# First cross attention of a fused block: values in column halves, VectorE looks, ScalarE copies, units spread

### What does this kernel compute?

```python
q = (layernorm(x) @ Wq + bq).heads(16)        # 64 queries, head size 32
k = (ctx @ Wk + bk).heads(16)                 # 512 keys, from 384 columns
v = (ctx @ Wv + bv).heads(16)
attn = clip(q @ k.T * scale, -1e4, 1e4)
attn = softmax(attn)
attn = where(any(isnan(attn)), 1 / Nkv, attn) # over all 16 samples
x = x + (attn @ v) @ Wo + bo
```

### Which lines change?

- `weighted_values`: a step's four matmuls, each 128 rows of probabilities (two heads times 64 queries) by 66 columns of values (two heads), of which half of the results are not used, become eight: each head's 64 columns of `probsT` stationary, its own 33 columns of values moving, output rows 64e to 64e+63. `take_outputs` multiplies both heads in one instruction.
- All 14 NaN looks are made by VectorE in seven pairs, at steps 0, 1, 3, 5, 6, 8, 10, and ahead of the clamp of that step.
- All 16 copies of transposed probabilities are made by ScalarE.
- Units 6 to 15 stand beside steps 0, 1, 3 to 9 and 11 (before: 0 to 9) and in another order; the second sample's context is split in three parts at steps 1 and 2, not at once.
- The uniform output (for a NaN) is computed by fp32r matmuls on high and low parts, all at step 10.
- Loads: `x`, `wq` ahead of others; `wo` behind the second piece of `wqkv`; `wout` after 8 scores, `wpj` after 16 scores.
- Filler matmuls (`keep_warm`): 24 for 9 at the start; 1 for 2 in steps 13 to 15; two new pairs behind them.

```diff
 RING = 6
-BY_VECTOR = (0, 6, 10)
 VW = DH + 1
-BY_SCALAR = 10
-NANS = B * PAIRS + RESTS - len(BY_VECTOR)
+NANS = B * PAIRS + RESTS // 2
...
-    UNITS = [(kind, b, u) for b in range(B) for kind in ("keys", "values") for u in range(DC)]
-    BESIDE = {0: [6], 1: [7], **{n: [n + 6] for n in range(2, 10)}}
-    SEEN_BESIDE_BY_ACT = {1: (2,), 2: (3,), 3: (4,), 4: (5,), 6: (8,), 7: (9,), 8: (12,), 9: (13,)}
-    SEEN_BESIDE_BY_DVE = {0: 0, 6: 6, 8: 10}
+    UNITS = [(kind, 0, u) for kind in ("keys", "values") for u in range(DC)]
+    UNITS += [("values", 1, 0), ("keys", 1, 0), ("values", 1, 1), ("values", 1, 2), ("keys", 1, 1), ("values", 1, 3), ("keys", 1, 2), ("keys", 1, 3)]
+    BESIDE = {0: 6, 1: 7, 3: 8, 4: 9, 5: 10, 6: 11, 7: 12, 8: 13, 9: 14, 11: 15}
+    SEEN_BESIDE = {0: 0, 1: 2, 3: 4, 5: 6, 6: 8, 8: 10, 10: 12}
+    SPLIT_BESIDE = {1: (0,), 2: (1, 2)}
...
-        pairs_before = sum(i >= v for v in BY_VECTOR)
-        if any(i in (v, v + 1) for v in BY_VECTOR):
-            return seen_by_dve, pairs_before
-        return seen_by_act, i + 1 - 2 * pairs_before
-    def turned_copied(n):
-        return (copied_by_dve, n + 1) if n < BY_SCALAR else (copied_by_act, n + 1 - BY_SCALAR)
+        return rest_seen, i // 2 + 1
+    def buffer(i):
+        return rest[(i + 2) % RING]
...
             sp.dma_start(ctx_raw[0][:, c, :], a["ctx"][:, 0, c, :]).then_inc(ctx0_loaded[c], DMA)
-        for i in (1, 2):
-            sp.dma_start(wk_raw[:, :, WK_PARTS[i]], a["wk"][:, :, WK_PARTS[i]]).then_inc(wk_loaded[i], DMA)
+        sp.dma_start(wk_raw[:, :, WK_PARTS[1]], a["wk"][:, :, WK_PARTS[1]]).then_inc(wk_loaded[1], DMA)
         sp.dma_start(resid[:], a["x"]).then_inc(x_loaded, DMA)
+        sp.dma_start(wk_raw[:, :, WK_PARTS[2]], a["wk"][:, :, WK_PARTS[2]]).then_inc(wk_loaded[2], DMA)
         sp.dma_start(col_biases[:], a["col_biases"]).then_inc(cols_loaded, DMA)
+        sp.dma_start(wq[:], a["wq"]).then_inc(wq_loaded, DMA)
         sp.dma_start(wv_raw[:], a["wv"]).then_inc(wv_loaded, DMA)
-        sp.dma_start(wq[:], a["wq"]).then_inc(wq_loaded, DMA)
         sp.dma_start(ctx_raw[1][:], a["ctx"][:, 1]).then_inc(ctx1_loaded, DMA)
...
-            sp.dma_start(rest[(i + 2) % RING][:], a["rest"][:, i * REST:(i + 1) * REST]).then_inc(rest_loaded[(i + 2) % RING], DMA)
-            if i == 8:
-                sp.dma_start(wo[:], a["wo"]).then_inc(wo_loaded, DMA)
+            sp.dma_start(buffer(i)[:], a["rest"][:, i * REST:(i + 1) * REST]).then_inc(rest_loaded[(i + 2) % RING], DMA)
...
             sp.wait_ge(*seen(last))
-            if last > 10:
-                sp.wait_ge(*seen(11))
             sp.dma_start(wqkv[:, piece], a["wqkv"][:, piece]).then_inc(wqkv_loaded[piece], DMA)
-        sp.wait_ge(q_ready, 1)
+            if piece == PIECES[1]:
+                sp.dma_start(wo[:], a["wo"]).then_inc(wo_loaded, DMA)
...
+        sp.wait_ge(scores_ready, PAIRS)
+        sp.dma_start(wout[:], a["wout"]).then_inc(wout_loaded, DMA)
         sp.wait_ge(scores_ready, B * PAIRS)
-        sp.dma_start(wout[:], a["wout"]).then_inc(wout_loaded, DMA)
+        sp.wait_ge(uniform_turned, 1)
+        for i in range(4):
+            sp.dma_start(wpj_raw[:, 4 * i:4 * i + 4, 0:D], a["wpj"][:, 4 * i:4 * i + 4, :]).then_inc(wpj_loaded[i], DMA)
         sp.wait_ge(piece_ready, 2)
         sp.dma_start(bfc_raw[:], a["b_fc"]).then_inc(bfc_loaded, DMA)
-        for i in range(4):
-            sp.dma_start(wpj_raw[:, 4 * i:4 * i + 4, 0:D], a["wpj"][:, 4 * i:4 * i + 4, :]).then_inc(wpj_loaded[i], DMA)
...
     def _(act):
-        def see_rest(i):
-            k = seen(i)[1]
-            act.wait_ge(rest_loaded[(i + 2) % RING], (i // RING + 1) * DMA)
-            act.activation(rest[(i + 2) % RING][:], rest[(i + 2) % RING][:], ACT.Copy, scale=0.0,
-                           accum_out=nansum[:, B * PAIRS + k - 1:B * PAIRS + k]).then_inc(seen_by_act, 1)
...
         unit(0)
+        take_norm(0)
         unit(1)
-        take_norm(0)
         unit(2)
...
         unit(4)
-        act.wait_ge(ctx1_loaded, DMA)
-        for c in range(CC):
-            act.activation(cth[1][:, c, :], ctx_raw[1][:, c, :], ACT.Copy, accum_out=ctxsum[:, c, 1:2]).then_inc(ctx_high, 1)
         def copy_turned(n):
             act.wait_ge(turned, n + 1)
-            act.wait_ge(pv_ready, n - 1)
-            act.copy(probsT[n % 2][:], T_ps[n % 2][:]).then_inc(copied_by_act, 1)
+            if n >= 2:
+                act.wait_ge(pv_ready, n - 1)
+            act.copy(probsT[n % 2][:], T_ps[n % 2][:]).then_inc(probs_copied, 1)
+        def high_context(c):
+            act.activation(cth[1][:, c, :], ctx_raw[1][:, c, :], ACT.Copy, accum_out=ctxsum[:, c, 1:2]).then_inc(ctx_high, 1)
         unit(5)
+        act.wait_ge(ctx1_loaded, DMA)
         for n in range(B * PAIRS):
             exponentials(n)
-            if n > BY_SCALAR:
+            if n >= 1:
                 copy_turned(n - 1)
-            for w in BESIDE.get(n, ()):
-                unit(w)
-            for i in SEEN_BESIDE_BY_ACT.get(n, ()):
-                see_rest(i)
+            if n in BESIDE:
+                unit(BESIDE[n])
+            for c in SPLIT_BESIDE.get(n, ()):
+                high_context(c)
         copy_turned(B * PAIRS - 1)
...
-            first, second = rest[(i + 2) % RING], rest[(i + 3) % RING]
-            k = seen(i)[1]
+            first, second = buffer(i), buffer(i + 1)
             for n in (i, i + 1):
                 dve.wait_ge(rest_loaded[(n + 2) % RING], (n // RING + 1) * DMA)
-            at_k = NANS - len(BY_VECTOR) + k - 1
-            dve.scalar_tensor_tensor(first[:], first[:], 0.0, second[:], ALU.mult, ALU.mult, accum_out=nansum[:, at_k:at_k + 1]).then_inc(seen_by_dve, 1)
+            at_k = B * PAIRS + i // 2
+            dve.scalar_tensor_tensor(first[:], first[:], 0.0, second[:], ALU.mult, ALU.mult, accum_out=nansum[:, at_k:at_k + 1]).then_inc(rest_seen, 1)
...
-        def copy_turned(n):
-            dve.wait_ge(turned, n + 1)
-            if n >= 2:
-                dve.wait_ge(pv_ready, n - 1)
-            dve.tensor_copy(probsT[n % 2][:], T_ps[n % 2][:]).then_inc(copied_by_dve, 1)
...
             dve.wait_ge(pv_ready, 4 * g + 4)
-            o = O_ps[g % 2][:, 0:8 * VW].rearrange("p (j e d) -> p j e d", j=4, e=2)
-            dve.reciprocal(rsum[:], o[:, :, 0, DH]).then_inc(sum_inverted, 1)
+            o = O_ps[g % 2][:, 0:4 * VW].rearrange("p (j d) -> p j d", j=4)
+            dve.reciprocal(rsum[:], o[:, :, DH]).then_inc(sum_inverted, 1)
             dve.wait_ge(sum_inverted, g + 1)
-            for e in range(2):
-                rows = slice(64 * e, 64 * e + 64)
-                dst = outs[rows, b, half * P:(half + 1) * P].rearrange("p (h e) -> p h e", h=4)
-                dve.tensor_tensor(dst, o[rows, :, e, 0:DH], rsum[rows].unsqueeze(2).to_broadcast((64, 4, DH)), ALU.mult).then_inc(out_taken, 1)
+            dst = outs[:, b, half * P:(half + 1) * P].rearrange("p (h e) -> p h e", h=4)
+            dve.tensor_tensor(dst, o[:, :, 0:DH], rsum[:].unsqueeze(2).to_broadcast((P, 4, DH)), ALU.mult).then_inc(out_taken, 1)
...
                 maximum(n + 1)
-            if 0 < n <= BY_SCALAR:
-                copy_turned(n - 1)
+            if n in SEEN_BESIDE:
+                see_rest(SEEN_BESIDE[n])
             clamp(n)
-            for w in BESIDE.get(n, ()):
-                unit(w)
-            if n == 0:
-                dve.wait_ge(ctx_high, 2 * CC)
-                low(ctl[1][:], ctx_raw[1][:], cth[1][:], ctx_low)
+            for c in SPLIT_BESIDE.get(n, ()):
+                dve.wait_ge(ctx_high, CC + c + 1)
+                low(ctl[1][:, c, :], ctx_raw[1][:, c, :], cth[1][:, c, :], ctx_low)
+            if n in BESIDE:
+                unit(BESIDE[n])
+            if n == 4:
                 dve.tensor_scalar(ctxmean[:], ctxsum[:], 1.0 / S, None, ALU.mult).then_inc(mean_ready, 1)
-            if n in SEEN_BESIDE_BY_DVE:
-                see_rest(SEEN_BESIDE_BY_DVE[n])
+                dve.wait_ge(mean_ready, 1)
+                dve.tensor_copy(mean_parts[:, :, 0, :], ctxmean[:]).then_inc(mean_ready, 1)
+                dve.wait_ge(mean_ready, 2)
+                low(mean_parts[:, :, 1, :], ctxmean[:], mean_parts[:, :, 0, :], mean_ready)
+                dve.wait_ge(ident_ready, 2)
+                dve.tensor_tensor(both_parts[:], ident[0:2 * B, 0:B], ident[0:2 * B, B:2 * B], ALU.add).then_inc(mean_ready, 1)
             if n % 4 == 2 and n > 4:
...
                 dve.wait_ge(uniform_summed, 1)
-                dve.tensor_copy(uniform_rows[:], U[0][0:B, :]).then_inc(uniform_copied, 1)
+                dve.tensor_copy(uniform_rows[:], U[0][0:2 * B, :]).then_inc(uniform_copied, 1)
             if n == 14:
...
         dve.wait_ge(exp_done, N)
-        dve.wait_ge(seen_by_act, RESTS - 2 * len(BY_VECTOR))
-        dve.wait_ge(seen_by_dve, len(BY_VECTOR))
+        dve.wait_ge(rest_seen, RESTS // 2)
```

(53 more changed lines are left out.)

### Where does the old version spend its time?

The page is one execution under the profiler, slowest core; times in us unless marked ns, Lnnn a source line. Parts: engine busy times, 40 slices in busy tenths (PEclk is TensorE's granted clock), DMA queues, the critical chain, the costliest instruction groups (busy, mean ns, idle before and its releaser), DMA issues.

```text
span 163.1 us, 2770 instructions; the slowest of 8 cores (159.0 to 163.1 us)
## 1 busy us (share of the span) xinstructions
PE 151.8 (93%) x1064; PEld 124.5 (76%) x1064; DVE 116.0 (71%) x216; ACT 97.6 (60%) x173; POOL 21.9 (13%) x27
## 2 busy tenths in 40 slices
PE   7696899799999999699999999999999999899993
PEld 7454697588888888565997769998647889778992
DVE  0447869899888997574564489835939949999543
ACT  3456759759999881886360041114589899893500
POOL 8201000000000000000000053000824531700000
PEclk9999999999999999999998799999999999999999
DMA  4899999955999979999999999889971000000001
GB/s 111 154 297 346 330 344 328 334 208 167 273 272 323 343 281 294 297 303 344 350 321 338 352 340 346 273 225 354 345 289 57 0 0 0 0 4 0 0 0 64
DMA packets 8884, 36.72 MB, mean 225 GB/s; under 512 B 868, under 2 KB 2404, under 8 KB 7112
## 3 DMA queue, kind: packets, MB, share of 16 engines
q1 hardware_dynamic: 8872, 36.55, 69.3%
HBM read 36.29 MB, written 0.26 MB: 224 GB/s over the span
## 4 chain that ended last, share of the span: by engine, by line
issue 50%; PE 36%; DMA 5%; DVE 4%; SPq 2%; POOL 1%; ACT 0%; POOLq 0%
PE banks L1063 9%; PE banks L1192 5%; DMA resid<-x_dram 5%; PE banks L1169 5%; PE banks L1071 4%; PE banks L1134 4%; DVE stats L583 1%; PE banks L1116 1%; PE banks L1091 1%; PE banks L930 1%; PE banks L1182 1%; PE banks L1104 1%; PE banks L924 1%; POOL rstd L363 1%; SPq L302 1%
## 5 line engine op out<-in xcount | busy, mean ns | idle before, releaser
L363 POOL TENSOR_TENSOR rstd<-variance,power 128x1 f32<-128x1 f32 x4 | 3.3, 821 | 95.9 <-DVE variance L590 95.9
L976 PE MATMUL banks<-vals,probsT 128*128 128x66 f32 x128 | 16.2, 267 | 0.0
L406 ACT ACTIVATE rest<-rest 128x1792 f32<-128x1792 f32 x8 | 13.6, 1703 | 3.2 <-DMA rest<-rest_dram 3.0
L976 PEld LDWEIGHTS banks<-vals,probsT 128*128 128x128 f32 x128 | 15.6, 192 | 0.0
L1063 PE MATMUL banks<-xnT,wqkv 128*128 128x128 f32 x128 | 14.7, 276 | 0.0
L930 PE MATMUL banks<-ones 128*128 128x128 f32 x88 | 13.6, 309 | 1.0 <-DVE ones L624 1.0
L1063 PEld LDWEIGHTS banks<-xnT,wqkv 128*128 128x128 f32 x128 | 14.4, 192 | 0.1
L930 PEld LDWEIGHTS banks<-ones 128*128 128x128 f32 x88 | 12.6, 220 | 2.3 <-issue 1.1
L655 DVE TENSOR_REDUCE rawmax<-banks 128x1 f32<-128x512 f32 x16 | 11.0, 690 | 3.4 <-PE banks L958 3.2
L612 DVE SCALAR_TENSOR_TENSOR keys<-banks,col_biases,keys 64x512 fp32r<-64x512 f32 x16 | 12.0, 750 | 1.9 <-ACT keys L414 1.4
L915 PE MATMUL banks<-cth,wkh 128*128 128x512 f32 x24 | 10.6, 444 | 2.4 <-DVE ctl L604 1.6
(11 more groups left out here) (175 smaller groups left out, 343.8 us busy)
## 6 DMA issues: line engine op xcount, KB each, us to landing
rest<-rest_dram SPq DMA_DIRECT2D x14, 896.0 KB, 13.0
wqkv<-wqkv_dram SPq DMA_DIRECT2D x6, 1024.0 KB, 14.2
wfc_raw<-wfc_dram SPq DMA_DIRECT2D x4, 1024.0 KB, 23.1
wpj_raw<-wpj_dram SPq DMA_DIRECT2D x4, 1024.0 KB, 13.3
wout<-wout_dram SPq DMA_DIRECT2D x1, 2048.0 KB, 26.2
wq<-wq_dram SPq DMA_DIRECT2D x1, 1024.0 KB, 12.3
wo<-wo_dram SPq DMA_DIRECT2D x1, 1024.0 KB, 14.4
ctx_raw<-ctx_dram SPq DMA_DIRECT2D x3, 256.0 KB, 4.8
```

The costliest lines, as they stand in the source:

```text
L406: act.activation(rest[(i + 2) % RING][:], rest[(i + 2) % RING][:], ACT.Copy, scale=0.0, accum_out=nansum[:, B * PAIRS + k - 1:B * PAIRS + ...
L976: mm = pe.matmul(O_ps[g % 2][:, (j % 4) * 2 * VW:(j % 4 + 1) * 2 * VW], probsT[n % 2][:, c * P:(c + 1) * P], pair, start=(c == 0), stop=(c ...
```

### What were the times without the change?

| what | before |
| --- | --- |
| time, median of 3 runs | 165.77 us (163.98 to 166.48) |
| the profiled execution's own time | 164.88 us |
| span of its slowest core, shown here | 163.1 us (the 8 cores: 159.0 to 163.1) |
| PE busy / PE weight loads busy | 151.8 us (93%) / 124.5 us (76%) |
| DVE (VectorE) busy / ACT (ScalarE) busy | 116.0 us (71%) / 97.6 us (60%) |
| DMA | 36.72 MB, mean 225 GB/s |
| mean granted TensorE clock, by core | 0.979 to 1.000 |

### What did the forecast say?

It took TensorE to bound the first attention: from 165.8 us, some 7.5 us saved on the value and uniform products, plus 3 us of new waiting, gave about 161 us; predicted 161.0 us, range 157.0 to 165.5.

### Did it help?

New time over old: 1.008, so slower.

| | before | changed |
| --- | --- | --- |
| median of 20 runs, us | 165.17 (163.12 to 181.36) | 166.07 (164.85 to 183.53) |
| ratio to before, 95% interval | | 1.008 (1.004 to 1.012) |
| profiled execution, its own time / span of the slowest core | 164.88 / 163.1 | 165.97 / 164.1 |
| first scores to output projection, a core at full clock | 59.7 | 62.1 |

The change made the kernel slower by 0.8%.

The account below looks back on a forecast made before the run.

Parts of the forecast that it names:

- The value product shrinks from 1.00 to 0.55 us a step, 6.4 us in all: First attention, TensorE: a step's product with the values, as 16 smaller records, saves 0.4 us a step over 16 steps, 6.4 us.
- The uniform product takes half, 1.5 us less: First attention, TensorE: the uniform product's 6 records at two passes take 3.1 us; one-pass form saves 1.5 us.
- 1 to 2 us of waiting behind looks that no unit covers, 3 us in all: Around steps 2 and 10, transposes wait for the clamp behind VectorE's look: 1 to 2 us each, 3 us in all.
- The clock: I count nothing: Between 87 and 97 us, clock granted at 0.83: fillers may win up to 1 us, thinner steps cost as much; nothing counted.
- The loads come no later: Loads: they arrive no later than before and the later stages follow the shift; no time counted.
- Strongest way to the other side: VectorE becomes the bound, TensorE idles and its clock falls, 169 us: First attention: looks ahead of each clamp, 14 us, lie open in part, giving 169 us; chance of a slower kernel 0.07.

### Why was the prediction wrong?

The prediction: 161 us (157 to 165.5), 2.9% faster. Measured: 0.8% slower, 166.07 against 165.17 us.

**The main cause.** The saving that the forecast rests on was counted at 6.4 us and is 2.3: by so much the column halves alone shortened the path from the first scores to the output projection (59.7 to 57.4 us on a core that hardly waited). The new schedule took back more than that. The last two units of the attention, now both keys, stand at steps 9 and 11 and the whole uniform product at step 10, which made TensorE wait 1.3 us twice for the low part of keys; and VectorE's looks ahead of the clamp made it wait another 1.8 us. On top, each compared run had a core with a clock loss that costs 2.8 us; in the profile it falls right behind one of these waits. Two things had to be undone together. With VectorE's looks cut short alone the kernel still took 1.010 of before, and both waits for keys and the clock losses stayed. With the last unit at step 10 and the uniform product at step 11, at full looks, a core's path (from the first scores to the output projection) went from 62.1 to 61.1 us only and seven of the eight cores lost clock: the transposes then waited up to 1.4 us for the clamp behind a look. With both it took 0.975, and the two waits and the clock losses were gone.

**"The value product shrinks from 1.00 to 0.55 us a step, 6.4 us in all": mis-sized.** The new product was right (0.59 us from start to start). The 1.00 us for the old one was the time of a group whose end overlaps what follows: from its start to the next start it was 0.82. And the matmuls around it took 0.12 us more than before, so a step with a unit gained 0.11 us; one without gained 0.25 (2.64 us for 2.89). With the halves alone the path of a core that hardly waited got 2.3 us shorter, not 6.4. This is the largest error of the forecast. The Trainium skill, page "TensorE: Matmul & The Clock Gate", section "Part 3: Packing small matmuls — row/col tiling", says that matmuls whose outputs lie in different column groups of the array run at the same time. The trace agrees in direction: 37 ns for a record with 64 stationary and 33 moving columns against 102 for one with 128 and 66 (0.59 us / 16 and 0.82 / 8). The fewer moving columns are hardly what does it, since the second attention's records with 64 stationary and 64 moving columns take 36 ns (1.15 us / 32).

**"The uniform product takes half, 1.5 us less": held**, 1.4 us for six records where it took three times 0.95. But turning its result now takes eight records and 0.97 us where it took four and 0.34, which I did not count. (The two savings, 6.4 and 1.5, make 7.9; I wrote some 7.5.)

**"1 to 2 us of waiting behind looks that no unit covers, 3 us in all": the sum was too small and the main mechanism missing.** The new waits are 4.7 us on a core at full clock. The look behind step 2 costs 1.02 us, as read. The two largest have nothing to do with a look: with the looks moved back to ScalarE they stayed at 1.3 us each. They end a chain of three: ScalarE's copy of the transposes, ScalarE's high keys (1.39 us), VectorE's low keys (1.53 us). Before, the last keys were made at step 5 and the units behind them were values, which one copy empties. I judged the placing of units by whether it covers a wait and never asked when its own result is read. The sum on a core's path: 4.7 of waits, 0.6 for the turning and 0.5 for more filler matmuls ahead of the projection (1.9 us for 1.4), less 2.3 for the halves and 1.4 for the uniform product, is 2.1 us; 2.4 were measured. The Trainium skill, page "TensorEngine Tiling (Array Packing)", section "PSUM Bottleneck", warns that tiling makes TensorE faster but not the emptying of PSUM. The trace agrees in part: the first wait for keys (1.34 us) is one for a PSUM bank to be emptied. But the units were not tiled, and with the halves alone there is no such wait, so here it comes from the placing.

**"The clock: I count nothing": wrong, in both directions.** In the kernel before, the slowest core of the profile ran at half clock for about 3.4 us at the start of the projection. In the changed kernel no core of the profile loses clock there. Its half clock falls into the attention: 163.6 us for a core with one such loss, 160.8 without, and each compared run has such a core.

**"The loads come no later": true, and worth more than I saw.** The slowest core before waited 1.6 us of TensorE's time for the last pieces of `rest`. In the changed kernel the look that frees their buffers stands one step earlier, and on the core read at full clock no engine waits for them. This is one of three reasons why 2.4 us more on a core's path cost only 0.9 us in the median; an earlier start and the clock at the projection are the others. From the slowest core before to the slowest one changed, the first scores come 1.1 us earlier (25.5 us for 26.6), the path with its waits and half clock is 3.7 us longer (65.1 for 61.4), and what lies behind it is 1.6 us shorter (73.5 for 75.1): 1.0 us in all, as the spans say (164.1 and 163.1). No run separates the new order of the loads from the 15 more filler matmuls at the start. The halves alone gave 1.000, and with that look one step earlier 0.988 (0.975 to 1.000).

**"Strongest way to the other side: VectorE becomes the bound, TensorE idles and its clock falls, 169 us":** the parts were right, in a smaller size, but VectorE's looks were only one of two causes. The prediction gave a time within 2% of before a chance of 0.27 and a slower one 0.07, together too little for a change that reorders four engines.

What stays open: why the clock falls on some cores and not on others with the same waits (the losses went together with the waits, but no run changes the clock alone); and what the ten copies moved to ScalarE and the new order of the units cost, since neither was undone alone. With short looks and the move the path is still 2.0 us longer than with the halves alone (59.4 and 57.4 us).

### What carries over to other kernels?

Take a group's cost from the start of it to the start of the next group; its busy time contains an overlap that does not come back when the group shrinks. When a piece of work is moved in a tuned schedule, list who reads its result and what stands between, queue by queue: here copy, high part and low part took 4.2 us from the last matmul to the free bank. And before a gain on one core's path is counted, see what the slowest of all cores waits for: the halves shortened the path of an unhindered core by 2.3 us, but the kernel only became faster, by 1.2% (0 to 2.5), when a buffer was also freed one step earlier.

### What did the hardware show that was not expected?

- Going from full 128x128 transposes to matmuls with 64 stationary columns costs about 0.1 us a time: 0.53 us for the transposes up to the next group, 0.43 before.
- Waits of 1.25 and 0.35 us within 1.4 us were followed by 6.6 us at a granted clock of 0.50, on one core of the profile; on the seven others the same waits left it at 1.00. On one of these seven it had been at 0.50 for about 3.4 us behind the wait of 1.34 us at step 10.
- With 15 more filler matmuls at the start no core of the changed kernel's profile lost clock in the first 26 us; before, two of eight did (0.50 from about 8 to 15 us). The order of the loads changed too, so the cause is not shown.
